# The residual multiplied as it is and scaled afterwards in four stages of a four-layer decoder, single-head products made ahead of time, and attention values with tokens on partitions

### Which function is being tuned?

```python
def _layernorm(x, axis=-1, eps=1e-05):
    m = jnp.mean(x, axis=axis, keepdims=True)
    v = jnp.var(x, axis=axis, keepdims=True)
    return (x - m) / jnp.sqrt(v + eps)
# layer 0: rope attention; retention: q * scan(0.9 * r + k * v); butterfly MLP
# layer 1: code filter; masked cross attention; mixture of 8 linear experts, top 2
# layer 2: relative attention; relu cross attention; attention + mixture of experts
# layer 3: geodesic attention; single-head cross attention; mixture of 8 MLPs
def _L0_xattn_ref(q, k, v):                 # q = layernorm(x), k = v = ctx
    _, rs = jax.lax.scan(step, r0, kv)      # r = 0.9 * r + kv_t
    return q * jnp.swapaxes(rs, 0, 1)
def _L1_ffn_ref(x, Wg, bg, We, be):
    gate = jax.nn.softmax(x @ Wg + bg, axis=-1)
    topk_vals, topk_idx = jax.lax.top_k(gate, TOP_K)
    ...
    y = jnp.einsum('bsi,eoi->bseo', x, We) + be[None, None, :, :]
    out = jnp.einsum('bseo,bse->bso', y, gate_sparse)
def _L2_xattn_ref(q, k, v, Wq, Wk, Wv):     # heads of relu(q Wq), relu(k Wk), relu(v Wv)
    E = NORM * jnp.einsum('bqhd,bkhd->bhqk', qh, kh)
    A = jax.nn.softmax(E, axis=-1)
    out = jnp.einsum('bhqk,bkhd->bqhd', A, vh)
def _L3_xattn_ref(query, value, Wq, bq, Wk, bk, Wv, bv):
    Q = jnp.einsum('bsd,du->bsu', query, Wq) + bq
    K = jnp.einsum('btd,du->btu', value, Wk) + bk
    V = jnp.einsum('btd,du->btu', value, Wv) + bv
    weights = jax.nn.softmax(jnp.einsum('bsu,btu->bst', Q, K) / jnp.sqrt(d_k), axis=-1)
    return jnp.einsum('bst,btu->bsu', weights, V)
# every stage: x = x + stage(_layernorm(x), ...)
```

### What does the change do?

In four stages (retention, the linear experts of layer 1, the relu attention of layer 2, the single-head attention of layer 3) the residual itself is turned and multiplied. The mean is taken out by weights that are multiplied by the centring matrix once (four more products and copies ahead of the lift's), and 1/sqrt(variance) multiplies the product: the gates, the score differences, or the final addition. Retention subtracts the mean and multiplies in one instruction and scales in a second. For the single-head attention the keys, the values, the product of query weights and keys and the row of the query bias are made during the relative attention of layer 2 and kept in SBUF. In all attentions of many heads the product of probabilities and values has the probabilities as the stationary operand and the values, 16 columns a head, as the moving one, with tokens on the partitions of the output; the copy `oT` and the products that turned it are gone. All strings of `ORDER` are new.

```diff
...
-        "024610636733270377177776170420211500110101010100110011010011",
+        "012661733737663774177727204201150110100010100110101100101100",
...
+            def x_transpose(self, u):
+                self.seen.next(var_ready[u])
+                self.wait(xn_ready[u])
+                nc.tensor.transpose(own[u][:, :128], x_all[:, batch_columns(u)], ident).then_inc(xnT_psum[u], 1)
...
-            def values_of(self, u, g, n=SEQ):
-                for b in range(2):
-                    for pair in range(g * PER_GROUP // 2, g * PER_GROUP // 2 + 2):
-                        h, t, rows = 2 * pair + b, pair // 4, 32 * (pair % 4)
-                        last = nc.tensor.matmul(own[u][rows:rows + 32, t * 128:t * 128 + n],
-                                                v32[u][0:n, pair, 2 * b:2 * b + 2, :],
-                                                sx[u][0:n, h * 128:h * 128 + n], start=(b == 0), stop=(b == 1))
+            def values_of(self, u, g):
+                for h in range(g * PER_GROUP, g * PER_GROUP + PER_GROUP):
+                    last = nc.tensor.matmul(own[u][:, h * SLOT:h * SLOT + SLOT], sx[u][:, h * 128:h * 128 + 128],
+                                            v32[u][:, h // 2, 3 * (h % 2), :], start=True, stop=True)
                 return last
...
-            def values_transpose(self, u, n=SEQ):
-                self.wait(oT_ready[u])
-                for t in range(2):
-                    last = nc.tensor.transpose(own[u][0:n, t * 128:t * 128 + 128], oT[u][:, t * 128:t * 128 + n], ident)\
-                        if n == SEQ else \
-                        nc.tensor.matmul(own[u][0:n, t * 128:t * 128 + 128], oT[u][:, t * 128:t * 128 + n], ident,
-                                         start=True, stop=True)
-                last.then_inc(o_psum[u], 1)
+                    last.then_inc(o_psum[u], 1)
...
             def single_keys_values(self, u):
-                self.take_bank(KEYS_BANK, v_ready[u])
+                self.take_bank(KEYS_BANK, act_for_pe[u], 2)
                 nc.tensor.matmul(keys_bank[:, 0:128], field("L3_xattn_WkT"), ctxT[u][:, :], start=True, stop=True)
-                self.values(u, "L3_xattn", ctxT, keys_bank[:, 128:256]).then_inc(kv_psum[u], 1)
-            def single_queries(self, u):
+                self.values(u, "L3_xattn", ctxT, keys_bank[:, 128:256]).then_inc(qk_psum[u], 1)
+            def single_products(self, u):
+                self.pe.wait_ge(lift_ready, 4)
+                self.wait(act_for_pe[u])
+                keys = plane(qk[u], 2)
+                nc.tensor.matmul(keys_bank[:, 256:384], field("L3_xattn_WqT"), keys, start=True, stop=True)
+                nc.tensor.matmul(keys_bank[:, 384:512], field("L3_xattn_bq"), keys, start=True, stop=True).then_inc(qk_psum[u], 1)
+                self.seen.next(act_for_pe[u])
+            def single_scores(self, u):
                 self.normed(u)
-                nc.tensor.matmul(own[u][:, 0:128], field("L3_xattn_WqT"), xnT[u][:, :], start=True, stop=True)\
-                    .then_inc(qk_psum[u], 1)
-            def single_scores(self, u):
-                self.wait(q_ready[u])
-                self.seen.next(k_ready[u])
-                nc.tensor.matmul(own[u][:, 0:128], plane(qk[u], 0), plane(qk[u], 2), start=True, stop=True)\
+                nc.tensor.matmul(own[u][:, 0:128], xnT[u][:, :], single_m[u][:, :], start=True, stop=True)\
                     .then_inc(scores_psum[u], 1)
...
+            def stats_alone(self, u, n=SEQ):
+                yield from self.after(nc.vector.bn_stats(stats[u][0:n, 0:6], self.x[u]))
+                nc.vector.bn_aggr(mv[u][0:n, :], stats[u][0:n, :]).then_inc(var_ready[u], 1)
+                yield
+            def added(self, u, ins):
+                ins.then_inc(xn_ready[u], 1)
+                yield
+                self.wait(xn_ready[u])
...
+                if raw:
+                    nc.vector.scalar_tensor_tensor(out=group_heads(summed[u], g, SEQ), in0=by_head(bank(g), PER_GROUP),
+                                                   scalar=rs[u][:, 1:2], in1=per_head(minus_m, SEQ), op0=ALU.mult, op1=ALU.add)\
+                        .then_inc(shift_ready[u], 1)
+                    return
...
+                    if raw:
+                        yield from self.after(last)
+                        if half == 0:
+                            self.wait(rstd_ready[u])
+                        last = nc.vector.tensor_scalar(hs[u][:, heads], hs[u][:, heads], rs[u][:, 1:2], None, ALU.mult)
+                    last.then_inc(max_ready[u], 1)
...
             def retain(self, u, n):
+                self.seen.next(var_ready[u])
+                self.wait(var_ready[u])
                 self.wait(y_psum[u])
-                self.wait(xn_ready[u])
-                yield from self.after(nc.vector.tensor_tensor(att[u][0:n, :], xn[u][0:n, :], own[u][0:n, 0:128], ALU.mult))
-                nc.vector.tensor_tensor(self.x[u], self.x[u], att[u][0:n, :], ALU.add).then_inc(retained[u], 1)
+                yield from self.after(nc.vector.scalar_tensor_tensor(
+                    out=att[u][0:n, :], in0=self.x[u], scalar=mv[u][0:n, 0:1], in1=own[u][0:n, 0:128],
+                    op0=ALU.subtract, op1=ALU.mult))
+                self.wait(rstd_ready[u])
+                nc.vector.scalar_tensor_tensor(out=self.x[u], in0=att[u][0:n, :], scalar=rs[u][0:n, 1:2], in1=self.x[u],
+                                               op0=ALU.mult, op1=ALU.add).then_inc(retained[u], 1)
...
+            def scale_gates(self, u):
+                yield from self.after(nc.vector.tensor_scalar(gate[u][:, 56:64], gate[u][:, 0:EXPERTS], rs[u][:, 1:2], None, ALU.mult))
...
             def single_max(self, u):
                 self.wait(scores_psum[u])
-                m = hs[u][:, 2:3]
-                yield from self.after(nc.vector.tensor_reduce(m, own[u][:, 0:128], AX, ALU.max, negate=True))
-                nc.vector.tensor_scalar(m, m, DIM ** -0.5, None, ALU.mult).then_inc(scores_taken[u], 1)
+                self.wait(rstd_ready[u])
+                scaled = pT[u][:, 0:128]
+                yield from self.after(nc.vector.scalar_tensor_tensor(out=scaled, in0=own[u][:, 0:128], scalar=rs[u][:, 1:2],
+                                                                     in1=single_row[u][:, :], op0=ALU.mult, op1=ALU.add))
+                nc.vector.tensor_reduce(hs[u][:, 2:3], scaled, AX, ALU.max, negate=True).then_inc(scores_taken[u], 1)
...
-            def take_output(self, u, n=SEQ):
-                self.wait(oT_psum[u])
-                nc.scalar.copy(oT[u][:, 0:2 * n], own[u][:, 0:2 * n]).then_inc(oT_ready[u], 1)
...
+                self.act.wait_ge(o_psum[u], PRODUCTS_TO_RELATIVE)
                 yield self.take_cross_values(u, ACT.Relu)
                 yield self.norm(u)
                 yield self.take_queries(u, ACT.Relu)
-                yield from self.attention(u)
+                yield from self.attention(u, rs[u][:, 1:2])
...
-                    pe.wait_ge(lift_made, 2)
-                    pe.wait_ge(later_in[0], 16)
-                    for i, (at, n) in enumerate(pieces):
+                    pe.wait_ge(later_in[1], 16)
+                    for i, (at, n) in enumerate(centred + pieces):
+                        if i == len(centred):
+                            pe.wait_ge(lift_made, 2)
+                            pe.wait_ge(later_in[0], 16)
                         t.holder.take(i % 4, lift_ready, i + 1)
-                        nc.tensor.matmul(bank(i % 4)[:, 0:n], lift[:, :], pack["later"][:, at:at + n],
-                                         start=True, stop=True).then_inc(lift_psum, 1)
+                        weights = pack["later"][:, at:at + n]
+                        if at == turned_at:
+                            pair = weights, field("centre")
+                        else:
+                            pair = field("centre") if i < len(centred) else lift[:, :], weights
+                        nc.tensor.matmul(bank(i % 4)[:, 0:n], *pair, start=True, stop=True).then_inc(lift_psum, 1)
...
+        "L1_ffn_Wg": w["L1_ffn_Wg"], "L1_ffn_WeT": w["L1_ffn_We"].transpose(2, 0, 1).reshape(DIM, -1),
+        "L2_xattn_WqT": w["L2_xattn_Wq"].T, "L3_xattn_WqT": w["L3_xattn_Wq"],
+        "centre": np.eye(DIM) - 1.0 / DIM,
...
```

More of the change, by code:

```diff
@@ L1 @@
 from contextlib import ExitStack
+from functools import partial
 import numpy as np
@@ new lines @@
+        "177107759961010119101099071710101110109990999091101011000001111001019001000101101070001910990111"
+        "111110709910000000011071011191110101010101190099999010011999001010911101717010999999910101000109"
+        "099991109911111101110190990191900000000010099019000091111119999919999991011909990011110991010101"
+        "101011110101110010101000000000000000",
+    "vector":
+        "201002121122182882828181188123128007222422422412410401101011012166166006666610610606616066106066"
```

(92 more changed lines are left out.)

70 lines of the change are left out of this document (28 added, 42 removed).

### Where does the old version spend its time?

One profiled execution on the slowest core, in us unless ns is written; L12 is line 12 of the kernel. 1 busy time (PEld: TensorE's weight loads), 2 busy tenths in 40 slices (PEclk: granted clock), 3 DMA queues, 4 the chain that ended last, 5 costly groups with the idle time before them and its releaser, 6 DMA issues.

```text
span 274.3 us, 4374 instructions; the slowest of 8 cores (266.0 to 274.3 us)
## 1 busy us (share of the span) xinstructions
PE 225.2 (82%) x1641; PEld 143.0 (52%) x1641; DVE 156.6 (57%) x475; ACT 124.3 (45%) x288; POOL 46.4 (17%) x97
## 2 busy tenths in 40 slices
PE   8778869897987789899888878778585939899996
PEld 2446735663444546453544564436131315589996
DVE  2489497574476476422476666765953936525222
ACT  1105543587244313320635455235299997353331
POOL 5496704132000010300120120020000000000000
PEclk9977999999999878678999979968976886999999
DMA  5999950000000000594700000000000000000000
GB/s 118 298 346 321 333 204 0 4 0 0 0 2 0 4 0 0 223 243 171 132 2 0 4 0 0 4 0 0 2 0 0 0 1 0 2 0 2 0 12 10
DMA packets 7270, 16.73 MB, mean 61 GB/s; under 512 B 449, under 2 KB 5585, under 8 KB 6865
## 3 DMA queue, kind: packets, MB, share of 16 engines
q1 hardware_dynamic: 7250, 16.46, 19.7%
HBM read 13.18 MB, written 3.28 MB: 60 GB/s over the span
## 4 chain that ended last, share of the span: by engine, by line
PE 45%; DVE 31%; ACT 12%; DMA 6%; issue 3%; POOL 1%; SPq 1%; DVEq 0%; ACTq 0%
DVE hs L1019 7%; PE own L670 5%; PE core L682 5%; DVE pT L996 5%; PE core L499 5%; PE core L508 3%; PE core L489 3%; DMA first<-in_first 3%; DMA sx<-shift 2%; ACT L120 2%; DVE x_all L1101 2%; PE aside L1969 2%; DVE hs L1171 2%; ACT sx L1369 2%; DMA shift<-sx 2%
## 5 line engine op out<-in xcount | busy, mean ns | idle before, releaser
L1624 POOL TENSOR_TENSOR rs<-mv,minus_half 128x1 f32<-128x1 f32 (+1 forms) x27 | 15.0, 554 | 157.3 <-DVE mv L926 157.2
L1969 PE MATMUL aside<-warm 128*128 128x512 bf16 x98 | 35.9, 459 | 0.0
L1019 DVE TENSOR_REDUCE hs<-core 128x8 f32<-128x1024 f32 x20 | 24.3, 1217 | 14.9 <-PE core L499 14.9
L508 PE MATMUL core<-first,pT 128*128 128x128 f32 x160 | 26.3, 302 | 7.1 <-DVE pT L996 5.9
L1369 ACT ACTIVATE sx<-core 128x512 f32<-128x512 f32 x40 | 23.5, 600 | 10.7 <-PE core L508 10.5
L508 PEld LDWEIGHTS core<-first,pT 128*128 128x128 f32 x160 | 19.8, 154 | 13.5 <-DVE pT L996 11.4
L528 PE MATMUL own<-sx,v 128*32 128x128 f32 x384 | 20.2, 286 | 1.2 <-DVE v L1174 0.8
L996 DVE TENSOR_TENSOR pT<-core,hs 128x512 f32<-128x512 f32 x30 | 19.9, 684 | 0.5
L1328 ACT COPY xnT<-own 128x128 f32<-128x128 f32 (+1 forms) x24 | 6.2, 258 | 29.0 <-PE own L410 28.8
L1969 PEld LDWEIGHTS aside<-warm 128*128 128x128 bf16 x98 | 10.7, 117 | 15.8 <-issue 13.9
L1101 DVE SCALAR_TENSOR_TENSOR x_all<-core,gate,x_all 128x128 f32<-128x128 f32 x32 | 11.2, 349 | 13.2 <-PE core L682 12.8
(11 more groups left out here) (300 smaller groups left out, 436.7 us busy)
## 6 DMA issues: line engine op xcount, KB each, us to landing
later<-in_later SPq DMA_DIRECT2D x1, 2404.5 KB, 20.1
later<-in_later SPq DMA_DIRECT2D x1, 2244.0 KB, 25.9
later<-in_later SPq DMA_DIRECT2D x1, 2048.0 KB, 31.7
sx<-shift SPq DMA_DIRECT2D x8, 256.0 KB, 5.0
shift<-sx SPq DMA_DIRECT2D x2, 768.0 KB, 4.6
shift<-pT SPq DMA_DIRECT2D x2, 768.0 KB, 3.7
blocks<-in_blocks SPq DMA_DIRECT2D x2, 576.0 KB, 10.4
stages<-in_stages SPq DMA_DIRECT2D x2, 512.0 KB, 12.0
```

Of the source, the lines that this page charges most:

```text
L508: last = nc.tensor.transpose(out, rows, ident)
L1019: nc.vector.tensor_reduce(hs[u][:, heads], by_head(core[:, half * HALF:half * HALF + HALF], HEADS // 2), AX, ALU.max, negate=True).then_in ...
L1624: nc.gpsimd.tensor_tensor(rs[u][0:n, 1:2], mv[u][0:n, 1:2], minus_half[0:n, :], ALU.pow).then_inc(rstd_ready[u], 1)
L1969: nc.tensor.matmul(aside[:, :], warm[:, 0:128], warm[:, :], start=True, stop=True)
```

### How long did it take before?

| what | value |
|---|---|
| median of 3 runs | 274.85 us (274.83 to 275.79) |
| profiled execution, its time | 276.09 us |
| its span on the slowest core (core 7) | 274.3 us |
| PE, PEld busy | 225.2 us (82%), 143.0 us (52%) |
| DVE, ACT, POOL busy | 156.6, 124.3, 46.4 us |
| the chain that ended last | PE 45%, DVE 31%, ACT 12%, DMA 6% |
| the stretch of the attentions of layer 2, 148 to 178 us | PE busy 24.5, DVE 21.2, ACT 14.2 us of 30 |
| the last 34 us, the mixture of MLPs | PE busy 31.4 us of 34 |
| filler products (line 1969) | 98 of 459 ns, 35.9 us |

### What happened to the run time?

Slower: a run takes 9.3% more time than it did.

The changed kernel took 303.59 us (median of 4, 299.23 to 303.83) beside 275.32 us of the kernel before (median of 4): the ratio is 1.093, with a 95% interval of 1.078 to 1.109. Ratios here compare the undisturbed executions alone (299.23 and 303.36 us of the changed kernel), the medians are of all. The profiled execution took 299.23 us, its span on core 5 was 297.4 us.

A forecast was written before the change was run, and what follows sets the result against it. Between 40 and 240 us no engine alone was taken to bound the kernel, but a chain hopping between engines. Of about 11 us of chain steps half should come through: 274.85 - 6.5 + 1.2 = 269.5 us, between 264 and 275 us.

The forecast's parts named there:

- I expect them to be about as long together.: Value products: loading 128 columns of probabilities a head instead of 32 of values leaves their total time about the same.
- The other side: Slower case: value products no longer overlap in TensorE's row strips, ending at 277 us; slower by over 0.5% had chance 0.18.
- each 1 us longer: Slower case: twelve sets of 16 value products each lengthen by 1 us; centring and new order take up the rest.
- The turning of the output: Many-head attentions: removing a copy and two products, about 0.9 us a stage, gains up to 5.4 us over six stages.
- The norm beside the product: Stages turning the residual itself: the 1.55 us norm leaves the chain, up to 4.7 us over three stages, retention perhaps 0.5.
- 4.7 + 0.5 + 0.9 us: Gains: norm in three stages of layers 1 to 3, norm in retention, single-head attention's query product and copy.
- 1.2 us for the centring: Net cost in the sum; centring products at the lift take some 2.3 us, of which filler time may absorb some.
- The last 34 us are TensorE work that the change leaves alone: Mixture of MLPs at the kernel's end: 34 us of TensorE work, unaffected by the change.

The follow-up runs named there:

- the wide form: Changed kernel with each full-lane value product moving 128 columns (its 16 value columns eight times over) in place of 16, same stationary operand: 281.91 us, ratio 1.018.

### Why was the prediction wrong?

The prediction was 269.5 us, between 264 and 275 us; the kernel takes 303.6 us. The main cause is the shape of one product. With the probabilities as the stationary operand and 16 columns of values moving, the 384 recorded value products keep TensorE busy for 56.1 us in place of 20.2 us, and they lower its mean granted clock from 0.93 to 0.85. That product alone, put into the kernel before, takes it from 276.9 to 316.5 us (312.8 us at its fastest); the whole changed kernel with the product in its old shape (and not turned) takes 267.1 us.

- **The failed step: "I expect them to be about as long together."** The prediction saw that 128 columns of probabilities are loaded for each head in place of 32 of values, and set the price to zero; the only time beside it was the mean of 286 ns of a recorded product. That mean runs from the start of one product to its end, while others are under way. The pace stood in the same trace: 31 products in 1.32 us of the chain, 43 ns each (70 ns where they came in eights). The old code writes the outputs of neighbouring products to different strips of 32 partitions; that the strips are what makes them so quick was not tested by itself. The nearest price for 128 stationary columns stood there too: eight products of 128 by 128 in 0.89 us in the last stage, 111 ns each. Measured, the new ones go at 100 ns at full clock: 384 x (100 - 70) ns to 384 x (100 - 43) ns is 12 to 22 us more of TensorE, and the kernel that had 128 stationary columns but kept its clock was 14.8 us slower than the one with the old shape. The Trainium skill, page "TensorE: Matmul & The Clock Gate", section "LDWEIGHTS (loading the stationary operand)", lets the time of a load grow with the stationary columns alone, columns divided by 1.2 in ns, which gives 107 ns for 128 and 27 ns for 32. At full clock the trace's pace of 100 ns agrees with the first to 7%, and the old shape's 43 ns lie above the second; at half clock the pace was 190 ns (eight in 1.52 us), which it doesn't give.
- **The clock wasn't in the sum at all.** Where the narrow products came close together the granted clock went to 0.50, 1.2 GHz, and TensorE's products took about twice as long: eight value products 1.52 us in place of 0.80 us, two lift products 1.89 us in place of 0.86 us. With each product moving 128 columns instead of 16, everything else equal, the mean clock came back to 0.92 and the kernel to 281.9 us. So of the 36.5 us between 267.1 us (old shape) and 303.6 us, some 21.7 us are the clock and 14.8 us the 128 stationary columns; up to 4 us of the second are the wide form's extra moving columns.
- **The other side was named, and priced too low.** The prediction gave 277 us for value products that no longer overlap, "each 1 us longer" for twelve sets. A set of 32 records takes 4 x 0.80 = 3.2 us at full clock, 1.0 to 1.8 us more than before, and 4 x 1.52 = 6.1 us at half clock. So its 1 us a set was at the low end even without the clock, and it was not carried through: twelve sets at 1 us on top of 269.5 us make 281.5 us, not 277 us, and the stated range ended at 275 us. The kernel that kept its clock took 281.9 us; that the two numbers meet is partly luck, as the other terms were off too.
- **The turning of the output was put at 5.4 us, half of it hidden.** Taking the copy and the two turning products out of the kernel before gave a ratio of 0.997 (0.991 to 1.003): nothing measurable, and 2.5 us at most. On its chain the copy stood in two of twelve sets and the turning products in six, 2.3 us in all, so the term was too large before any hiding.
- **The norm beside the product is not shown by itself.** All that is new apart from the value product, the new order included, is worth about 9 us (267.1 against 276.9 us, less 0.8 us for the turning), so the direction of these terms together was right. The prediction's own terms for it were up to 4.7 + 0.5 + 0.9 us, before hiding, less 1.2 us for the centring. Raw residual, centring, early single-head products and new order weren't told apart. With the value product at no cost, as the prediction had it, 267.1 us lies inside its range; that is partly luck, since the turning, nearly half of its sum, gave next to nothing.
- **"The last 34 us are TensorE work that the change leaves alone" held but for its start**: the mixture of MLPs runs at the same pace after as before, eight products in 0.89 us, but its first 16 products took 3.77 us instead of 1.85 us, with the clock at 0.50 from 256 to 264 us, behind 24 narrow value products. With the old shape in the same order they took 2.07 us.

### What carries over to other kernels?

Price a matmul by the pace of its group, the time of n products from the timeline divided by n, and never by the mean duration of one. Swapping the operands to save a transpose turns 32 stationary and 128 moving columns into 128 and 16, and both ends cost: the load is four times as wide (14.8 us here), and so few moving columns may cost TensorE its clock (21.7 us here), while the turning that was saved was worth 0.8 us or nothing. Where several narrow products must follow each other, look at the granted clock; if it falls, moving more columns, even copies that are thrown away, can be faster than moving few (281.9 against 303.6 us here). Before counting a removed step as a gain, look how often it stands on the chain.

### What did the runs show of the hardware?

- A TensorE that is shown busy the whole time can lose its clock. From 154 to 158 us it was busy 4.00 of 4.00 us, and the clock was 0.53 in the next 4 us and 0.50 after that. The Trainium skill, page "TensorE: Matmul & The Clock Gate", section "What's actually happening", says that the clock is set by how busy the PE has been recently. By the profile's busy time that rule would have kept the clock at full; here the measurement decides. What differed between the kernel that lost the clock in this stretch (303.6 us) and the one that kept it (281.9 us) is only how many columns each product moved, 16 or 128. The ends of products in the profile are modelled, so busy time doesn't tell how much work was in it; whether that is the reason stays open.
- With 128 stationary columns and at full clock, eight times the moving columns lengthened the pace of a recorded product from 100 ns (eight in 0.80 us) to 111 ns (eight in 0.89 us).
- At half clock the pace of the narrow products was 190 ns (eight in 1.52 us), so their time follows the clock though they move only 16 columns.
